# Scores of attention batches 1 to 15 as three float32r matmuls, and the first feed-forward projection in two halves

## The edit

Batches 1 to 15 all take the three float32r matmuls. Slot 0 makes its normalised rows in two pieces. The weight steps start in slot 2 and end in slot 15 with step 15; steps 16 to 23 move to the end of phase 1 and into the chunks of block 0. The early rows of block 0 are normalised in slots 10 to 13 instead of 11 to 14. The product of the last batch goes to another bank. The squares of block 0 are all added by DMA, into two sums, which TensorE adds while it sums over partitions. The first projection holds four banks and goes over chunks 0 to 7 for all four tiles, then over chunks 8 to 15; the weights of its second half are cast on VectorE after the chunks.

```diff
     PER_J = 4
     NJ = HC // PER_J
     LAST = B - 1
-    LN2_AT = B - TPB - 1
-    SPLIT = (3, 4, 5, 6, 7, 8)
-    STEPS_OF_SLOT = {1: (0,), 2: (1, 2), 3: (3, 4), 4: (5,), 5: (6,), 6: (7,), 7: (8, 9), 9: (10, 11), 10: (12, 13),
-                     11: (14,), 12: (15,), 13: (16,), 14: (17,), 15: (18, 19)}
-    TURNS_AT = {2: (1, 2), 3: (3, 4), 4: (5,), 5: (6,), 6: (7, 8), 7: (9,), 8: (10,), 9: (11, 12), 10: (13,), 11: (14,),
-                12: (15,), 13: (16,), 14: (17, 18), 15: (19, 20), 16: (21,), 17: (22,), 18: (23,)}
-    STEP_OF_CHUNK = {0: 20, 2: 21, 4: 22, 6: 23}
-    MAGNITUDES_AT = {2: 22, 4: 23}
-    CASTS_AT = {6: (0,), 8: (1, 2), 9: (3, 4), 10: (5,), 11: (6,), 12: (7,), 14: (8, 9), 15: (10, 11, 12, 13, 14, 15)}
-    PASSES_OF_SLOT = (0, 0, 0, 3, 7, 10, 13, 16, 20, 25, 30, 34, 37, 41, 45, 50, 52)
-    PASSES_OF_CHUNK = (53, 55, 56, 58, 59, 61, 62, 64, 65, 67, 68, 70, 71, 72)
+    LN2_AT = B - TPB - 2
+    SPLIT = tuple(range(1, B))
+    STEPS_OF_SLOT = {2: (0,), 3: (1, 2), 4: (3,), 5: (4, 5), 6: (6,), 7: (7,), 8: (8,), 9: (9,), 10: (10,), 11: (11,),
+                     12: (12,), 13: (13,), 14: (14,), 15: (15,)}
+    TURNS_AT = {2: (1,), 3: (2, 3), 4: (4,), 5: (5, 6), 6: (7,), 7: (8,), 8: (9,), 9: (10,), 10: (11,), 11: (12,),
+                12: (13,), 13: (14,), 14: (15,), 15: (16, 17), 16: (18,), 17: (19,), 18: (20,)}
+    STEP_OF_CHUNK = {0: 17, 2: 18, 4: 19, 6: 20, 8: 21, 10: 22, 12: 23}
+    MAGNITUDES_AT = {0: 18, 2: 19, 4: 20, 6: 21, 8: 22, 10: 23}
+    CASTS_AT = {12: (0, 1), 13: (2, 3), 14: (4, 5), 15: (6, 7)}
+    PASSES_OF_SLOT = (0, 0, 0, 0, 4, 7, 11, 14, 18, 21, 24, 26, 28, 31, 34, 39, 42)
+    PASSES_OF_CHUNK = (43, 45, 46, 48, 49, 51, 52, 54, 55, 57, 58, 60, 61, 63, 64, 66)
     assert S == P and D == 512 and H == 4 * D and GU_STEPS == B
 
...
         attn_out, vt_bank = acc
+        last_out = pair[1][:, 1, :]
+        out_banks = [pair[0][:, 0, :], pair[0][:, 1, :], acc[0][:, :], acc[1][:, :]]
         ss_bank = w_bank[:, 0, 0:TPB]
...
                         gather_scales(n)
-                if b >= LAST - 1:
-                    turn_x2(b - (LAST - 1))
+                if b >= LAST - 2:
+                    turn_x2(b - (LAST - 2))
+            turn_x2(TPB - 1)
             for b in (LAST + 1, LAST + 2):
-                for n in STEPS_OF_SLOT[b - 2]:
+                for n in STEPS_OF_SLOT.get(b - 2, ()):
                     if n < GU_STEPS:
                         gather_scales(n)
             for i in range(8):
                 sp.wait_ge(gathered[i], 16 * (GU_STEPS // 8))
             sp.dma_start_transpose(row_group_scales[:, :, :, :, :].rearrange("p t k n g -> p (t k) (n g)"),
                                    group_scales[:, :]).then_inc(scales_turned, 16)
-            turn_x2(TPB - 2)
-            turn(TURNS_AT[LAST][-1] + 1)
-            turn_x2(TPB - 1)
-            for n in range(TURNS_AT[LAST][-1] + 2, STEPS):
+            for n in range(TURNS_AT[LAST][-1] + 1, STEPS):
                 turn(n)
 
...
-                    for c in range(HC - 2):
+                    for c in range(HC):
                         square_sum(c)
-                    pool.wait_ge(sq_summed[0], 16 * (HC // 2 - 1))
-                    pool.wait_ge(sq_summed[1], 16 * (HC // 2 - 1))
-                    nc.gpsimd.tensor_tensor(sq_acc[:, :], sq_acc[:, :], sq_sums[1][:, :], ALU.add).then_inc(sq_joined, 1)
-                    for p in range(2):
-                        pool.wait_ge(sq_joined, p + 1)
-                        pool.wait_ge(sq_ready, HC - 1 + p)
-                        nc.gpsimd.tensor_tensor(sq_acc[:, :], sq_acc[:, :], silu[p][:, :], ALU.add).then_inc(sq_joined, 1)
                     rstd2_of(TPB)
-                    x2_low(TPB, normed[0], x2_parts)
+                    x2_low(TPB, normed[0])
                     rstd2_of(TPB + 1)
+                    x2_low(TPB + 1, normed[0])
...
                     nc.scalar.activation(scores[b % 2][:, 2 * i:2 * i + 2, :], pair[i][:, :, :], ACT.Sigmoid,
                                          scale=float(S) ** -0.5).then_inc(sig_ready, 1)
+                    if i == 0 and ln2_slot(b - 1):
+                        t = b - 1 - LN2_AT
+                        x2_high(t, x2_early[t % 2])
                 if steps:
...
+            scale_out(ATTENTION_STEPS)
...
+                        if first and c in CASTS_AT:
+                            for i in CASTS_AT[c]:
+                                wp_out(i)
...
-            def ln1_apply(b, p):
+            def ln1_apply(b, p, columns=slice(0, D)):
                 dve.wait_ge(rstd_ready, b + 1)
                 wait(dve, qk_done, b * 2 - 2)
-                nc.vector.tensor_scalar(normed[p][:, :], row(X1, b), mean_var[p][:, 0:1], rstd[p][:, :],
+                nc.vector.tensor_scalar(normed[p][:, columns], X1[:, b, columns], mean_var[p][:, 0:1], rstd[p][:, :],
                                         ALU.subtract, ALU.mult).then_inc(q_ready, 1)
 
-            def low_parts(b):
-                made = SPLIT.index(b) * 2
-                dve.wait_ge(high_ready, made + 1)
+            def k_low(b):
+                dve.wait_ge(high_ready, SPLIT.index(b) * 2 + 1)
                 nc.vector.tensor_tensor(k_lo[b % 2][:, :], C[b % 2][:, :], k_hi[b % 2][:, :].bitcast(F32),
                                         ALU.subtract).then_inc(low_ready, 1)
-                dve.wait_ge(high_ready, made + 2)
+
+            def q_low(b):
+                dve.wait_ge(high_ready, SPLIT.index(b) * 2 + 2)
                 nc.vector.tensor_tensor(q_lo[b % 2][:, :], normed[b % 2][:, :], q_hi[b % 2][:, :].bitcast(F32),
                                         ALU.subtract).then_inc(low_ready, 1)
 
             def residual(b):
                 dve.wait_ge(av_done, b + 1)
-                nc.vector.tensor_tensor(row(X1, b), row(X1, b), attn_out[:, :], ALU.add).then_inc(res_ready, 1)
+                product = last_out if b == LAST else attn_out[:, :]
+                nc.vector.tensor_tensor(row(X1, b), row(X1, b), product, ALU.add).then_inc(res_ready, 1)
 
 
...
                     else:
                         q_sign(m)
+
+            def wp_cast(c):
+
+                f, column = c // CPS, c % CPS * P
+                dve.wait_ge(w_quant, GU_PAIRS + (f + 1) * NJ // 2)
+                dve.wait_ge(row_scaled, 2)
+                nc.vector.tensor_scalar(WpT[:, c, :].rearrange("p (j d) -> p j d", d=P),
+                                        wp[:, f * NJ:(f + 1) * NJ, column:column + P],
+                                        row_up[:, c:c + 1], None, ALU.mult).then_inc(wp_late, 1)
 
             def row_scales():
...
             ln1_variance(0, 0)
-            ln1_apply(0, 0)
+            ln1_apply(0, 0, slice(0, P))
+            ln1_apply(0, 0, slice(P, D))
             ln1_stats(1)
             ln1_stats_made(1)
             ln1_aggregate(1, 1)
             ln1_variance(1, 1)
             ln1_apply(1, 1)
+            k_low(1)
+            q_low(1)
...
                 ahead = b + 2 <= LAST
                 if 2 <= b + 1 <= LAST:
                     ln1_apply(b + 1, 1 - p)
-                if 2 <= b <= LN2_AT:
+                if b >= 2:
                     residual(b - 2)
-                quantise(at, min(at + 1, end))
                 if ahead:
                     ln1_stats(b + 2)
-                if b + 1 in SPLIT:
-                    low_parts(b + 1)
-                if ln2_slot(b):
-                    ln2_stats(b - LN2_AT)
+                quantise(at, min(at + 1, end))
                 if ahead:
                     ln1_stats_made(b + 2)
                     ln1_aggregate(b + 2, p)
-                quantise(min(at + 1, end), min(at + 2, end))
+                if 2 <= b + 1 <= LAST:
+                    k_low(b + 1)
+                if ahead:
+                    ln1_variance(b + 2, p)
+                if ln2_slot(b):
+                    ln2_stats(b - LN2_AT)
+                if 2 <= b + 1 <= LAST:
+                    q_low(b + 1)
                 if ln2_slot(b):
                     ln2_stats_made(b - LN2_AT)
                     ln2_aggregate(b - LN2_AT)
-                if ahead:
-                    ln1_variance(b + 2, p)
-                if b == LAST:
-                    residual(b - 1)
+                quantise(min(at + 1, end), min(at + 2, end))
                 if ln2_slot(b):
                     ln2_variance(b - LN2_AT)
                 quantise(min(at + 2, end), min(at + 3, end))
...
             quantise(PASSES_OF_SLOT[LAST], PASSES_OF_SLOT[LAST + 1])
+            residual(LAST - 1)
             row_scales()
...
+                    at, end = PASSES_OF_CHUNK[-1], (Q_OPS + 1) * STEPS // 2
+                    for t in (TPB, TPB + 1):
+                        ln2_stats(t)
+                        ln2_stats_made(t)
+                        ln2_aggregate(t)
+                        quantise(at, at + 1)
+                        ln2_variance(t)
+                        quantise(at + 1, at + 3)
```

(132 more changed lines are left out.)

## The program it belongs to

```python
x = x + xattn(layernorm(x), ctx, ctx)
x = x + ffn(layernorm(x), w_gate_up, w_proj)
# xattn, for each of 16 batches, d = 128 rows, n = m = 512 columns:
#   score = sigmoid(einsum('dn,dm->nm', Q, K) / sqrt(128))
#   out   = einsum('vn,nm->vm', V, score)
# ffn:
#   wq_gu, wq_p = ternary_quant(w_gate_up), ternary_quant(w_proj)
#       bf16; in groups of 64: scale = mean|w|, q = clip(round(w / scale), -1, 1), w_hat = q * scale
#   gate, up = split(x @ wq_gu.T)
#   h = silu(gate) * up                      # 2048 columns
#   out = rms_norm(h) @ wq_p.T
```

## The kernel as it stood

| | |
|---|---|
| Time, median of 3 runs | 474.36 us (472.03 to 474.48) |
| Profiled execution, its own time | 471.65 us |
| Span of the profiled execution | 469.8 us |
| TensorE busy | 463.4 us, 99% of the span |
| VectorE busy | 316.6 us, 67% |
| ScalarE busy | 198.7 us, 42% |
| GpSimd busy | 154.4 us, 33% |
| Granted TensorE clock | 1.00 throughout |
| A quantising pass of VectorE, mean of one (five kinds; the floor L591) | 1.21 to 1.29 us; 0.72 us |
| VectorE, low part of Q (L578), mean of one | 0.684 us |
| GpSimd, low part of a row in block 0 (L332), mean of one | 1.456 us |

### Profiler output for the unedited kernel

The page is one execution under the profiler, slowest core; times in us unless marked ns, Lnnn a source line. Parts: engine busy times, 40 slices in busy tenths (PEclk is TensorE's granted clock), DMA queues, the critical chain, the costliest instruction groups (busy, mean ns, idle before and its releaser), DMA issues.

```text
span 469.8 us, 6431 instructions
## 1 busy us (share of the span) xinstructions
PE 463.4 (99%) x1970; PEld 219.4 (47%) x1970; DVE 316.6 (67%) x438; ACT 198.7 (42%) x288; POOL 154.4 (33%) x150
## 2 busy tenths in 40 slices
PE   8899999999999999999999999999999999999997
PEld 4356654444444444444444454444445444444443
DVE  5359999798787876434899841398995028888511
ACT  3788866757657686511343300134331003333100
POOL 4113331446202223531465530055644004334200
PEclk9999999999999999999999999999999999999999
DMA  8988898799903443142111011111011110000011
GB/s 212 222 195 160 159 209 125 140 128 184 161 25 75 78 71 67 24 90 68 22 22 22 0 30 38 45 22 22 0 22 22 45 45 2 0 0 0 0 46 45
DMA packets 56914, 33.40 MB, mean 71 GB/s; under 512 B 43936, under 2 KB 48032, under 8 KB 56896
## 3 DMA queue, kind: packets, MB, share of 16 engines
q1 hardware_dynamic: 49504, 23.21, 22.7%
q0 software_dynamic: 7392, 9.96, 13.9%
HBM read 20.97 MB, written 4.19 MB: 54 GB/s over the span
## 4 chain that ended last, share of the span: by engine, by line
PE 96%; DMA 3%; DVE 0%; ACT 0%; issue 0%; POOL 0%; POOLq 0%
PE pair L903 47%; PE acc L924 24%; PE acc L847 12%; PE pair L830 6%; PE w_bank L838 2%; DMA w_in<-w_gate_up 2%; PE acc L814 1%; PE pair L826 1%; PE pair L828 1%; PE pair L827 1%; DMA WT<-w_in 1%; PE w_bank L936 1%; ACT w_abs L442 0%; DVE X L797 0%; DVE X L583 0%
## 5 line engine op out<-in xcount | busy, mean ns | idle before, releaser
L903 PE MATMUL pair<-x2T,WT 128*128 128x512 f16 (+1 forms) x1024 | 222.3, 379 | 0.0
L903 PEld LDWEIGHTS pair<-x2T,WT 128*128 (+1 forms) x1024 | 100.2, 98 | 121.1 <-issue 0.6
L381 POOL TENSOR_TENSOR sq_acc<-sq_acc,silu 128x512 f32<-128x512 f32 x48 | 62.1, 1293 | 136.8 <-ACT silu L522 136.8
L779 DVE SCALAR_TENSOR_TENSOR h_lo<-h,row_down,h_hi 128x512 f32 (+1 forms) x64 | 98.6, 1541 | 6.6 <-ACT h_hi L520 1.6
L924 PE MATMUL acc<-WpT,h_lo 128*128 128x512 bf16 x256 | 97.0, 379 | 0.0
L924 PE MATMUL acc<-WpT,h_hi 128*128 128x512 bf16 x256 | 97.0, 379 | 0.0
L522 ACT ACTIVATE silu<-h 128x512 f32<-128x512 f32 x64 | 40.1, 626 | 91.9 <-DVE h L764 91.9
L512 ACT ACTIVATE silu<-pair 128x512 f32<-128x512 f32 x64 | 37.6, 588 | 74.1 <-PE pair L903 73.4
L764 DVE TENSOR_TENSOR h<-silu,pair 128x512 f32<-128x512 f32 x64 | 43.7, 683 | 22.2 <-ACT silu L512 9.3
L847 PE MATMUL acc<-scores,VT 128*128 128x512 f32 x128 | 57.6, 593 | 0.4 <-DVE X L583 0.4
L797 DVE SCALAR_TENSOR_TENSOR X<-acc,inv_rms,X 128x512 f32<-128x512 f32 (+1 forms) x16 | 12.0, 751 | 65.3 <-PE acc L924 60.3
(11 more groups left out here) (76 smaller groups left out, 373.5 us busy)
## 6 DMA issues: line engine op xcount, KB each, us to landing
X<-x SPq DMA_DIRECT2D x16, 256.0 KB, 3.8
C<-ctx SPq DMA_DIRECT2D x16, 256.0 KB, 3.4
w_in<-w_gate_up POOLq DMA_DIRECT2D x16, 256.0 KB, 5.0
out<-X SPq DMA_DIRECT2D x16, 256.0 KB, 2.0
w_in<-w_proj POOLq DMA_DIRECT2D x8, 256.0 KB, 6.4
sq_acc<-silu POOLq DMA_DIRECT2D x7, 256.0 KB, 3.3
normed<-silu POOLq DMA_DIRECT2D x7, 256.0 KB, 3.2
WT<-w_in SPq DMA_TRANSPOSE x16, 4.9
```

Of the source, the lines that this page charges most:

```text
L381: nc.gpsimd.tensor_tensor(sq_acc[:, :], sq_acc[:, :], silu[cc % 2][:, :], ALU.add).then_inc(acc_ready, 1)
L779: nc.vector.scalar_tensor_tensor(row(h_lo, c), h[p][:, :], column(row_down, c), row(h_hi, c), ALU.mult, ALU.subtract).then_inc(hl_ready, 1)
L903: last = nc.tensor.matmul(pair[p][:, side, :], w[:, k * P:(k + 1) * P], rows, start=(k == 0 and part == 0), stop=(k == KD - 1 and part == 1))
```

## Forecast, written ahead of the run

TensorE was taken as the bound, busy 463.4 of 469.8 us. Terms summed to -7.9 us (about 464 from the profiled 471.65, 466.5 from the median); with 1 us allowed back, forecast 467.3 us, range 464.0 to 471.5.

## Timing with the edit

The edit saved 0.68% of the run time.

The changed kernel takes 469.14 us (median of 20 runs, 467.86 to 472.05). The kernel before, in 20 runs of its own by then, takes 472.04 us; the ratio is 0.9932, interval 0.9916 to 0.9947. By that ratio it is 3.2 us faster; the time is inside the range forecast, and the gain is under half of the 7.9 us that the sum came to. Of the 20 runs of the kernel before, 8 lie near 474 us and 12 near 472 us (in later runs of it those near 474 show a granted clock of 0.996, the others 1.00), and of the changed kernel one run shows 0.996, so between runs at the full clock the gain is nearer to 2.7 us than to 3.2. The profiled execution took 469.54 us, its span fell from 469.8 to 467.7 us.

The account below looks back on a forecast made before the run.

Parts of the forecast that it names:

- Scores: Attention: nine more batches (1, 2, 9 to 15) split, scores 2.75 us instead of 3.44 each, saving 6.2 us of TensorE.
- The step that failed: Split attention slots: VectorE, already busy 19.0 of 20 us, leaves TensorE no gap; added low parts offset by passes moved to block 0.
- The allowance of 1 us: Given back from the 7.9 us sum, for full VectorE and the tight tail of block 0.
- The strongest way to the other side: VectorE falls behind in slots 10 to 13 and before the second half projection: some 10 us of stalls, 476 us; slower 0.04.
- The tail of block 0: First half projection must fit six passes, two layer norms, eight casts; block 1's last row has three quarter-passes of the second.
- The two waits: TensorE's waits for the first weight step (1.2 us) and the residual before the last attention product (0.9 us) go.
- Normalising the first rows in pieces: Start of attention: making the first normalised rows in pieces starts the first scores perhaps 0.4 us earlier.
- squares: Block 0: TensorE sums two squares tiles instead of one, costing 0.8 us more.

## Afterwards

### Why the prediction was right, and where its sum was wrong

The direction was right and the time, 469.14 us against 467.3 forecast, lay in the range of 464.0 to 471.5. But a sum of 7.9 us with 1 us given back became 3.2 us (ratio 0.9932, interval 0.9916 to 0.9947).

- **Main cause of the outcome.** The kernel got faster because TensorE has 5.5 us less work (463.4 to 457.9 us busy; a slot with one weight step fell from 7.74 to 7.07 us), and its span fell by only 2.1 us because more than half of that came back as waits. The largest of them has one cause: a 4 KB transfer of group scales was issued behind two weight transposes, and VectorE stood 4.86 us for it and could not make that up. Slot 5 came out 2.16 us too long, slot 14 by 1.39. With this one transfer issued ahead of the transposes, and nothing else changed, the kernel took 466.38 us, ratio 0.9859 to the kernel before (0.9830 to 0.9889); the span of its profile is 464.4 us against 467.7, slot 5 is 2.15 us shorter and slot 14 by 1.04.
- **The point forecast was closer than its steps deserve.** It started from 474.36 us, the median of three runs; twenty runs of the same kernel gave 472.04. From there the same steps, 7.9 us off and 1 us back, give 465.1 us, 4.0 us below the measured time, and not 1.8. (From 474.36 they give 467.5 us; the forecast says 467.3.) That the time lay so near the forecast is in part luck with that start.
- **Scores: right in size, not a gain by themselves.** Nine batches at 0.69 us were said to save 6.2 us, and the slots agree (0.67 us each). But with all fifteen batches split and nothing else changed, the kernel before took 472.97 us, ratio 0.9998: VectorE was busy for 19.6 of 20 us in the last slots, and the lead of 3.0 us that TensorE had by slot 13 was lost there. So the rest of the change is needed to turn the shorter scores into time. That it is the passes moved into block 0 is likely, but not shown: no run moved them alone.
- **The step that failed: that VectorE at 19.0 of 20 us does no harm, since TensorE had no gap.** The stretch of before that was read, 40 to 60 us, shows VectorE full and TensorE without a gap, and that holds after as well: slots 6 to 12 run at 7.07 us each. What the stretch could not show is that an engine so full has next to nothing to make up a delay with: the scales came 3.4 us later than with the transfer early, VectorE was 3.3 us later in slot 10 and 3.4 us in slot 14, and by the start of slot 15 TensorE was 3.4 us later too. The allowance of 1 us was put on the end of block 0, while VectorE's delay cost 2.16 + 1.39 us in slots 5 and 14. What VectorE's first pass waits for, and where that transfer comes in the queue once the weight steps move from slot 1 to slot 2, was the thing to follow.
- **The strongest way to the other side, VectorE behind in slots 10 to 13: it did happen, at a small price.** VectorE lost some 3.2 us to TensorE between slots 10 and 14, by the start of its normalised rows, both in the changed kernel and with the scales' transfer early. It cost TensorE 1.39 us in slot 14 where the delay of slot 4 came on top, and 0.35 where it did not; the forecast had feared some 10 us, there and before the second half projection together. Moving four passes out of those slots did not settle it: slot 14 then waited 0.95 us for magnitudes whose buffers the passes free, and the time stayed at 468.93 us.
- **The tail of block 0: no loss.** The second half projection was feared to wait for VectorE's casts. The projection took 29.28 us, its 27.64 of before without squares and 1.68 of squares: no wait is left in it.
- **The two waits.** Both went, the 1.2 us for the first weight step and the gap before the last attention product. In place of the first came 0.94 us in slot 2, a loss that is not VectorE's: ScalarE stands 4.03 us for the context of batch 2, which it now needs for the high parts, and so makes these, and then the sigmoid that frees the scores' bank, late:

```profile
15.81 0.63 ACT L434 ACTIVATE k_hi<-C 128x512 fp32r<-128x512 f32 x1 [4.03 <-DMA C<-ctx]
...
16.87 1.92 ACT L485 ACTIVATE scores<-pair 128x1024 f32<-128x1024 f32 x2
...
18.02 0.47 PE L861 MATMUL pair<-k_hi,q_hi 128*128 128x512 f32 x1 [0.72 <-ACT scores L485]
```

  That is read from the trace alone; no run took it away.
- **Normalising the first rows in pieces** was put at 0.4 us. The first scores start at 6.62 us in both traces, and slot 1 at 10.07 against 10.25, 0.2 us. Even that is not shown to be a gain: in the three other profiled executions with the rows in pieces slot 1 starts at 9.76, 10.44 and 10.51 us.
- **Block 0's gate and up products** take 0.65 us more than before once weight sums of 0.43 us are counted out (58.93 less seven, 56.98 less four). It goes with one wait: TensorE stands 0.29 us for VectorE's product, behind a transfer of squares that took 7.60 us while four weight transposes were being issued. With the scales' transfer early and four passes moved, the trace has no such wait, and the stage takes 58.27 us, which is the time of before and three weight sums more. Why the transfer took so long was not tested.

The terms so corrected: 7.9, less 4.5 for slots 2, 5 and 14 (0.94 + 2.16 + 1.39), less 0.65, less 0.2 (pieces, 0.2 for 0.4), less 0.1 (squares, 0.89 for 0.8), leaves 2.45 us; the profiled spans differ by 2.1.

### What to carry to other kernels

When TensorE is made faster, look for the engine that becomes as full as it: a delay there is hardly made up, and it can show as a wait far behind its cause (here 60 us). Before moving work, follow the first consumer of each moved item back through the DMA queue that serves it, since a small transfer that somebody waits for must not be issued behind large ones that nobody waits for yet. When passes are moved to relieve an engine, check what else they release: here buffers of another engine. And start a forecast from enough runs: here three gave a median 2.3 us above that of twenty.

### What the runs showed of the hardware that was not expected

VectorE's instructions are stretched beside GpSimd's. In the changed kernel a low part of K takes 0.68 us as a rule, and 1.55 where GpSimd makes a low part of a row beside it:

```profile
95.52 1.16 POOL L341 TENSOR_TENSOR x_parts_early<-x_early,x_parts_early 128x512 f16<-128x512 f32 x1 [2.50 <-ACT x_parts_early L471]
...
95.67 1.55 DVE L580 TENSOR_TENSOR k_lo<-C,k_hi 128x512 fp32r<-128x512 f32 x1
...
97.81 0.67 DVE L585 TENSOR_TENSOR q_lo<-normed,q_hi 128x512 fp32r<-128x512 f32 x1
```

Here GpSimd's instruction starts first, VectorE's starts 0.15 us later and ends 0.54 us after GpSimd's. It happens again at 103.75 us (1.55) and at 113.98 (a pass of 2.07 us for 1.22), so a slot of late attention can hold 0.85 us more of VectorE's time than the usual lengths say. It goes the other way as well: the GpSimd instruction that is on record from 112.06 us takes 2.91 us for its 1.16, and a low part of Q (0.68 us) and a pass (1.22 us) of VectorE run at their usual length beside it. The Trainium skill, SBUF — State Buffer, section "SBUF: two separate sides", says that the two engines share a pair of ports that is an exclusive lock, held for a whole instruction by whichever starts first, and that a VectorE instruction with two inputs in SBUF falls under it against a GpSimd instruction that reads SBUF. The trace agrees, by its 1.55 us against 0.67 for instructions of one kind. With the scales' transfer early the low part of K at that place took 0.66 us, so part of the 1.04 us by which slot 14 was shorter there may be a collision that moved; no run separates it.

The issue of a transpose also holds the queue, and not always equally long: a weight transpose held it for 1.25 us in most slots and for 3.71 us in the second of the pair at 30.93, in front of the scales. The transfer of 4 KB behind it took 2.02 us by the chain of waits.
